# Routing of an MoE kernel: slot masks ahead of the block table, a small list for the first weight rows, closing parts in every group

**Trace summary.** One profiled execution on the slowest core, in us unless ns is written; L12 is line 12 of the kernel. 1 busy time (PEld: TensorE's weight loads), 2 busy tenths in 40 slices (PEclk: granted clock), 3 DMA queues, 4 the chain that ended last, 5 costly groups with the idle time before them and its releaser, 6 DMA issues.

```text
span 293.6 us, 6041 instructions
## 1 busy us (share of the span) xinstructions
PE 275.6 (94%) x1422; PEld 221.5 (75%) x1423; DVE 158.9 (54%) x322; ACT 145.0 (49%) x298; POOL 110.0 (37%) x94
## 2 busy tenths in 40 slices
PE   6999999999999999999999999899999999999950
PEld 2977887777677788888888888678888788787730
DVE  0893653988996777536435534853647433232310
ACT  2716624323486777537446636844847343433320
POOL 0000000002217254753745554465464555554430
PEclk9999999999999999999999999999999999999996
DMA  7995111005998999999995896596566666657252
GB/s 231 410 368 214 71 38 72 37 2 71 259 384 260 281 295 230 275 289 284 232 287 114 162 279 115 110 301 123 89 130 91 129 109 117 105 109 113 38 71 36
DMA packets 17494, 50.88 MB, mean 173 GB/s; under 512 B 3536, under 2 KB 3536, under 8 KB 17424
## 3 DMA queue, kind: packets, MB, share of 16 engines
q0 software_dynamic: 9744, 22.61, 41.4%
q1 hardware_dynamic: 7136, 25.81, 24.1%
q10 hardware_dynamic: 576, 2.10, 1.9%
HBM read 35.75 MB, written 16.85 MB: 179 GB/s over the span
## 4 chain that ended last, share of the span: by engine, by line
PE 75%; DVE 10%; ACT 4%; issue 3%; DMA 3%; DVEq 1%; POOLq 1%; SPq 0%; ACTq 0%
PE bank L929 22%; PE bank L931 21%; PE bank L930 21%; PE bank L1017 5%; DMA wcond<-cond_w 3%; PE bank L994 3%; DVE w_lo L642 2%; PE bank L955 1%; DVE z_lo L793 1%; ACT w_hi L431 1%; POOLq L93 1%; DVE acond L789 0%; DVE wc_lo L604 0%; ACT L454 0%; ACT o_sb L468 0%
## 5 line engine op out<-in xcount | busy, mean ns | idle before, releaser
L1202 POOL DMA_INDIRECT out_rows<-o_sb,row_i x34 | 55.0, 1618 | 37.6 <-issue 24.6
L929 PE MATMUL bank<-w_hi,x_hi 128*128 (+1 forms) x152 | 63.2, 416 | 0.3 <-issue 0.3
L931 PE MATMUL bank<-w_hi,x_lo 128*128 (+1 forms) x152 | 59.5, 391 | 0.0
L930 PE MATMUL bank<-w_lo,x_hi 128*128 (+1 forms) x152 | 59.4, 391 | 0.0
L1185 POOL DMA_INDIRECT xg<-y_rows,row_i x39 | 40.7, 1044 | 45.1 <-DVE acond L808 36.4
L642 DVE TENSOR_TENSOR w_lo<-raw,w_hi (+1 forms) x72 | 45.5, 685 | 9.7 <-ACT w_hi L431 9.1
L454 ACT ACTIVATE bcond<-bank 128x256 f32<-128x256 f32 x46 | 17.7, 384 | 53.0 <-PE bank L931 53.0
L468 ACT COPY o_sb<-bank 128x512 f32<-128x512 f32 x46 | 26.8, 583 | 33.6 <-PE bank L931 33.6
L793 DVE TENSOR_TENSOR z_lo<-bank,z_hi 128x256 fp32r<-128x256 f32 x46 | 19.3, 421 | 40.5 <-ACT z_hi L458 38.9
L431 ACT CAST w_hi<-raw (+1 forms) x72 | 39.6, 619 | 2.9 <-issue 2.5
L929 PE MATMUL bank<-w_hi,z_hi 128*128 (+1 forms) x92 | 37.3, 405 | 3.8 <-DVE z_lo L793 3.8
(11 more groups left out here) (158 smaller groups left out, 378.6 us busy)
## 6 DMA issues: line engine op xcount, KB each, us to landing
raw<-weights SPq DMA_DIRECT2D x24, 768.0 KB, 7.2
y_rows<-y_sb SPq DMA_DIRECT2D x8, 256.0 KB, 2.0
out_rows<-o_sb POOLq DMA_DIRECT2D x8, 256.0 KB, 7.5
xT<-x_t ACTq DMA_DIRECT2D x3, 512.0 KB, 8.0
xg<-y_rows,row_i POOLq DMA_INDIRECT x39, 4.2
out_rows<-o_sb,row_i POOLq DMA_INDIRECT x34, 5.0
xT<-x_t SPq DMA_DIRECT2D x1, 512.0 KB, 7.4
wcond<-cond_w SPq DMA_DIRECT2D x1, 512.0 KB, 9.5
```

The source lines that it names most:

```text
L929: mm(acc, hi(c), wh(c), start=(c == 0), stop=False)
L930: mm(acc, hi(c), wl(c), start=False, stop=False)
L931: last = mm(acc, lo(c), wh(c), start=False, stop=(c == of - 1))
L1202: pool.indirect_dma_start(out=out, out_offset=bass.IndirectOffsetOnAxis(ap=row_i[:, b:b + 1], axis=0), in_=o_sb[:, b % OUTS], in_offset=No ...
```

**Old kernel.**

| what | value |
|---|---|
| median of three runs (lowest to highest) | 295.54 us (295.44 to 295.66) |
| profiled execution | 295.37 us, span 293.6 us |
| TensorE (PE) busy | 275.6 us, 94% |
| VectorE (DVE) busy | 158.9 us, 54% |
| ScalarE (ACT) busy | 145.0 us, 49% |
| GpSimd (POOL) busy | 110.0 us, 37% |
| TensorE idle just before its second products, released by `z_lo` | 3.8 us in 6 waits, longest 1.0 us |

**Reference program.**

```python
h = cond(x)                              # x @ W.T + 2 * LoRA, with 2 of 8 language experts per token
scores = sigmoid(h @ gate_w.T) + bias    # 1024 tokens, width 512
topk_w, topk_idx = top_k(scores, 4)      # 4 of 16 experts for each token
topk_w = topk_w / sum(topk_w)
cw = sum(one_hot(topk_idx, 16) * topk_w)             # token x expert
z = silu(h @ Wg[e].T) * (h @ Wu[e].T) * cw[:, e]     # for each expert e, inner width 256
out = sum_e(z @ Wd[e].T) + shared(h)                 # shared: one more expert for all tokens
return x + out
```

**Modification.** Five things change. (1) VectorE assigns and parts the slots and builds the masks first; the block table (`count_entries`, `tabulate`, `count_groups`) moves behind `decode`, and its copy from PSUM behind three pieces of the first expert's weight split. (2) TensorE's `tables` moves from behind the fourth shared tile's first product to behind the seventh's, and `invert` runs in two halves instead of three thirds. (3) SyncE takes the weight rows of the first four experts from `first_rows`, which VectorE computes ahead of the slots. (4) VectorE reads its three registers from the table ahead of the last shared tile's `low_x`, and not behind the shared tiles. (5) ScalarE, VectorE and GpSimd get a closing part (`close`) inside every group, ahead of the group's blocks, skipped while groups follow; GpSimd's copies of the last row numbers go.

```diff
@@ SyncE
             def load(n, place):
-                row = sp.value_load(table[0:1, ROW, bass.ds(n, 1)], min_val=1, max_val=E)
+                known = isinstance(n, int) and n <= TOPK
+                row_at = first_rows[0:1, n - 1:n] if known else table[0:1, ROW, bass.ds(n, 1)]
+                row = sp.value_load(row_at, min_val=1, max_val=E)
...
-            sp.wait_ge(tables_ready, 1)
+            sp.wait_ge(first_rows_ready, 1)
             load(1, 1)
+            load(2, 2)
             sp.wait_ge(w_ready, 1)
             sp.dma_start(y_dram[0:TOK, D:YROW].rearrange("(t p) e -> p t e", p=P), w_token[:]).then_inc(w_stored, 16)
-            load(2, 2)
...
             load(RAWS + 1, 1)
+            sp.wait_ge(tables_ready, 1)
+            entries = sp.value_load(entry_count[0:1, 0:1], min_val=TOPK + 1, max_val=ENTRIES)
@@ ScalarE
-                if t == 5:
-                    number_tokens(0)
+                if t in (4, 5):
+                    number_tiles(t - 4)
                 gate(t, t % 2)
-                if t == 4:
-                    number_tiles(0)
+                if t in (4, 5):
+                    number_tokens(t - 4)
                 if t == TILES - 3:
-                    number_tiles(1)
-                    number_tokens(1)
                     fixed(1, 0, THIRD, None)
...
+            def close(g):
+
+                if g < GROUPS:
+                    with act.If(half > 0):
+                        block_steps(g * UNROLL + HEAD, g + SHARED_TURNS, HALF_GROUP)
+                        finish(g * UNROLL + (HEAD + HALF_GROUP - 1), HALF_GROUP - 1, g + (SHARED_TURNS + 1))
+                with act.If(half < 1):
+                    finish(g * UNROLL + (HEAD - 1), UNROLL - 1, g + SHARED_TURNS)
+
             def groups_from(g):
+                if g > 0:
+                    with act.If(groups < g + 1):
+                        close(g)
                 if g < GROUPS:
                     with act.If(groups > g):
                         block_steps(g * UNROLL + HEAD, g + SHARED_TURNS, UNROLL)
                         groups_from(g + 1)
 
             groups_from(0)
-            with act.If(half < 1):
-                finish(groups * UNROLL + (HEAD - 1), UNROLL - 1, groups + SHARED_TURNS)
...
@@ VectorE
+            def first_entries():
 
                 link(ts(live[:], blocks_f[:], 0.5, None, ALU.is_gt))
                 link(nc.vector.tensor_tensor_scan(nth[:], live[:], zero[:, 0:E], 0.0, ALU.add, ALU.add))
+                shape = [1, TOPK, E]
+                link(tt(below_nth[:], nth[0:1].unsqueeze(1).to_broadcast(shape),
+                        const("iota_lane", 1)[:, 1:TOPK + 1].unsqueeze(2).to_broadcast(shape), ALU.is_lt))
+                link(nc.vector.tensor_reduce(first_rows_f[:], below_nth[:], AX.X, ALU.add))
+                ts(first_rows[:], first_rows_f[:], 1.0, None, ALU.add).then_inc(first_rows_ready, 1)
...
-            after_z = {1: [order_choices], 3: [count_groups, rows_of_tables],
-                       4: [lambda: blocks_of_slots(0), lambda: blocks_of_slots(1)],
-                       5: [lambda: lanes(0, CHOICES // 4, CHOICES // 2), lambda: lanes(1, 0, CHOICES // 4)]}
+            after_z = {1: [order_choices], 3: [part_slots], 4: [lambda: blocks_of_slots(1), lambda: lanes(0, 0, CHOICES // 4)],
+                       5: [lambda: lanes(1, 0, CHOICES // 4), lambda: lanes(1, CHOICES // 4, CHOICES // 2)]}
             after_product = {0: [lambda: rank_experts(TILES // 2 - 1), choose], 1: [assign_blocks],
-                             2: [count_entries, tabulate], 3: [assign_slots, part_slots, weigh],
-                             4: [lambda: lanes(0, 0, CHOICES // 4)],
-                             5: [lambda: lanes(1, CHOICES // 4, CHOICES // 2)]}
+                             2: [first_entries, assign_slots], 3: [weigh, lambda: blocks_of_slots(0)],
+                             4: [lambda: lanes(0, CHOICES // 4, CHOICES // 2)],
+                             5: [count_entries, decode, tabulate, count_groups]}
...
                 if t == TILES - 1:
+                    dve.wait_ge(tables_ready, 1)
+                    of_step = None, None, dve.value_load(expert_at(0), min_val=0, max_val=E - 1)
+                    groups = dve.value_load(group_count[0:1, 0:1], min_val=1, max_val=GROUPS)
+                    half = dve.value_load(half_count[0:1, 0:1], min_val=0, max_val=1)
                     low_x(0, 0)
...
-                if t == TILES - 3:
+                if t == TILES - 2:
                     fixed(1, 0, HALF)
-                    decode()
-                    fixed(1, HALF, THIRD)
-                if t == TILES - 2:
-                    fixed(1, THIRD, PIECES)
+                    rows_of_tables()
+                    fixed(1, HALF, PIECES)
                     fixed(2, 0, 2 * THIRD - PIECES)
...
+            def close(g):
+                if g < GROUPS:
+                    with dve.If(half > 0):
+                        block_steps(g * UNROLL + HEAD, HALF_GROUP)
+                        low_z(g * UNROLL + (TILES + HEAD + HALF_GROUP - 1), (HEAD - 1) % 2)
+                with dve.If(half < 1):
+                    low_z(g * UNROLL + (TILES + HEAD - 1), (HEAD - 1) % 2)
+
             def groups_from(g):
+                if g > 0:
+                    with dve.If(groups < g + 1):
+                        close(g)
                 if g < GROUPS:
                     with dve.If(groups > g):
                         block_steps(g * UNROLL + HEAD, UNROLL)
                         groups_from(g + 1)
...
@@ TensorE
             shared_gate_up(3, range(DC // 2, DC)).then_inc(gu_done, 1)
-            tables()
             shared_down(2)
             for t in range(4, TILES):
 
                 inverting = t == TILES - 2
                 if inverting:
-                    invert(0, CHOICES // 3)
+                    invert(0, CHOICES // 2)
                 shared_gate_up(t, range(0, 1))
                 turn_z(t - 1, (t - 1) % 2)
                 if inverting:
-                    invert(CHOICES // 3, 2 * CHOICES // 3)
-                shared_gate_up(t, range(1, 2))
+                    invert(CHOICES // 2, CHOICES).then_inc(inverted, 1)
+                shared_gate_up(t, range(1, DC)).then_inc(gu_done, 1)
                 if inverting:
-                    invert(2 * CHOICES // 3, CHOICES).then_inc(inverted, 1)
-                shared_gate_up(t, range(2, DC)).then_inc(gu_done, 1)
+                    tables()
@@ GpSimd
-            pool.wait_ge(tables_ready, 1)
-            groups = pool.value_load(group_count[0:1, 0:1], min_val=1, max_val=GROUPS)
-            half = pool.value_load(half_count[0:1, 0:1], min_val=0, max_val=1)
             pool.wait_ge(rows_ready, 1)
             pool.wait_ge(w_stored, 16)
             for b in range(4):
                 gather(b, first=True)
             for t in range(4, TILES):
                 add_shared(t)
+            pool.wait_ge(tables_ready, 1)
...
+            def close(g):
+                end = HEAD + g * UNROLL
+                for b in range(end - 2, end):
+                    add_rows(b)
+                if g < GROUPS:
+                    with pool.If(half > 0):
+                        for b in range(end, end + HALF_GROUP):
+                            add_rows(b)
+
             def groups_from(g):
+                if g > 0:
+                    with pool.If(groups < g + 1):
+                        close(g)
...
-            for u in range(UNROLL - 2, UNROLL):
-                column_of_last(end - UNROLL + u, u)
...
-            for nth, u in enumerate(range(UNROLL - 2, UNROLL)):
-                add_last_rows(end - UNROLL + u, u, nth + 1)
```

More of the change, by code:

```diff
@@ L197, in build @@
         entry_count = sb("entry_count", [1, 1], I32)
+        below_nth = sb("below_nth", [1, TOPK, E])
+        first_rows_f = sb("first_rows_f", [1, TOPK])
+        first_rows = sb("first_rows", [1, TOPK], I32)
         total_i = sb("total_i", [1, 1], I32)
@@ L202, in build @@
         row_i = sb("row_i", [P, COLS], I32)
-        add_col = [sb(f"add_col{i}", [P, 1], I32) for i in range(4)]
         pipe = nc.sbuf_base + (-nc.sbuf_base) % 32
@@ L286, in build @@
         tables_ready = sem("tables_ready")
+        first_rows_ready = sem("first_rows_ready")
         xc_hi_ready = sem("xc_hi_ready")
@@ L294, in build @@
         rows_landed = [sem(f"rows_landed{i}") for i in range(OUTS)]
-        add_col_ready = sem("add_col_ready")
         pool_tick = sem("pool_tick")
@@ L351, in announce @@
                 sp.sem_inc(raw_ready, 1)
-            sp.wait_ge(tables_ready, 1)
+            sp.wait_ge(first_rows_ready, 1)
             load(1, 1)
+            load(2, 2)
             sp.wait_ge(w_ready, 1)
             sp.dma_start(y_dram[0:TOK, D:YROW].rearrange("(t p) e -> p t e", p=P), w_token[:]).then_inc(w_stored, 16)
-            load(2, 2)
             sp.wait_ge(w_split, 1)
             load(RAWS, 0)
```

(45 more changed lines are left out.)

**Predicted.** TensorE was taken to bound the kernel, at 94% of the span. From 295.54 us, 0.37 us came off for the closing parts, with some change either way from an about even routing stage: 295.2 us, range 293.9 to 296.8.

**Outcome.** New time over old: 1.0087, so slower.

The changed kernel takes 298.42 us (median; 297.26 to 299.7) against 295.6 us for the kernel before: 1.0087 times as long, with a 95% interval of 1.0053 to 1.0121. The forecast was 295.2 us. Each is taken against the kernel before as run in the same set (295.88 and 295.92 us in the later ones). The profiled execution took 298.33 us with a span of 296.5 us, 2.9 us more than the span of before.

What follows compares the result with a forecast made beforehand.

Steps and rivals of the forecast that it cites:

- Earlier weight loads and gathers win nothing, as TensorE waits for no transfer there.: Routing stage: starting weight loads and gathers earlier was given no gain, as TensorE waits for no transfer there.
- The routing stage comes out about even.: Routing stage: new TensorE waits of an estimated 2.4 us against 1.81 us and a few tenths more in the old order.
- the 2.4 of the forecast: Routing stage: estimated TensorE waits together, about 0.8 and 1.2 us at shared tiles six and seven, 0.4 before the first block.
- The closing parts win 0.37 us at the end.: Leaving the nested groups: VectorE idles 4.01 us but holds TensorE only 0.37 us, which the closing parts win.
- The rival: each skip over a closing part costs what leaving the groups did.: Seven skips at 4.01 us each, partly landing on TensorE: about 306 us; strongest way to slower, which got 0.24 in all.

Runs made afterwards that it cites:

- the routing alone: The changed kernel with the closing parts of ScalarE, VectorE and GpSimd put back behind the groups: 300.49 us, 1.0169 times the kernel before (1.01 to 1.0238).

**Why the prediction was wrong.**

The main cause of the slowdown is the order of transfers. The weight loads from the fifth expert's on started earlier, the fifth now ahead of GpSimd's addition of the last shared tile. Additions landed late beside them, and the gathers that stand behind the additions in GpSimd's order then held TensorE. With the fifth load held until the gather of block 4 had been issued, and all else as changed, the kernel took 296.65 us, 1.0004 times the kernel before (0.9974 to 1.0033), against 1.0087 (1.0053 to 1.0121) for the change as it was. The three loads behind moved along with it, by 3.3 to 6.3 us, so the run shows what the earlier loads cost and not what the fifth cost alone.

**"Earlier weight loads and gathers win nothing, as TensorE waits for no transfer there."** This is the step that failed. It is true that nothing was to be won; the step forgot that something could be lost. GpSimd issues gathers and additions of rows in one order, and an addition waits for the earlier ones to land. With the fifth load started at 100.88 instead of 102.96 us, the last shared addition took 7.9 us to land instead of 4.2, GpSimd's first addition of a block stood 4.14 us for it, a later one 6.08 us, the gather of block 8 was issued 5.4 us later than before, and TensorE, 0.56 us ahead at block 3, was 4.14 us behind at block 14. Its waits for gathers were 2.02 us in all, against none before, the longest 1.39 us at block 12; that gather stood behind an addition that waited for an earlier one, which took 9.6 us to land beside the eighth expert's load, started 5.7 us sooner than before. The gather of block 4 was not slowed against before (6.9 and 6.8 us to landing); it was issued 1.2 us later. The Trainium skill says on the page "DMA: Bandwidth & Descriptors", in "Queues, rings and completion order", that each DMA engine goes round the queues that have work, one packet at a time. The traces fit that, without showing the turns of the engines: the last shared addition landed in 7.9 us with the load in flight ahead of it and in 4.1 us with the load held.

Why the load came 2 us earlier is less firmly settled. SyncE starts it only when the fourth load has landed; the fourth started 0.76 us sooner (92.08 against 92.84 us), and SyncE stood 5.9 us for it instead of 7.8. In the changed kernel the store of the routing weights went behind the second load; the first gather waited for it to 86.25 us, and the third gather took 4.23 us. The DMA engines were busy for only 0.26 of 90 to 92 us and 0.40 of 92 to 94 us, where before it was 0.62 and 0.83, so the fourth load met less traffic. With only the store put back ahead of the second load the fifth started at 103.64 us, which supports this, but that kernel still took 297.34 us, 1.0037 times before (1.0003 to 1.0072). In its trace the last shared addition came at 102.64 us, GpSimd's two register reads, moved ahead of block 4's gather, left 1.20 us of idle time where back-to-back gathers have 0.30, and the gather came at 104.70 us, behind the load. TensorE waited 1.75 us for it and as long again at block 12.

**The routing stage comes out about even.** Right in outcome. Waits of 0.8 and 1.2 us were expected at the two last second products of the shared tiles; 0.74 and 0.79 us were measured. The 0.4 us expected ahead of the first block didn't come, so the waits were 1.53 us and not the 2.4 of the forecast, and TensorE was 0.59 us ahead at block 2 (100.30 against 100.89 us).

**The closing parts win 0.37 us at the end.** Right in kind, mis-sized. From the transposes of block 36 to the last row addition it was 19.54 us before and 17.92 us after, 1.62 us less. The forecast took 4.01 us of VectorE's idle time for the price of leaving the groups, though it ends on ScalarE's `z_hi` and an undisturbed block of that kernel has 1.65 us there; after, it is 1.82 us. It then counted the one wait of TensorE that the trace names, and passed over that the last two blocks stood 5.34 and 5.43 us apart where others stand 4.76, and that GpSimd's last addition followed the last product's start by 3.07 us (281.97 to 285.04), 2.55 after (285.47 to 288.02).

**The rival: each skip over a closing part costs what leaving the groups did.** It was priced at 306 us for seven skips, and something of the kind shows at one. Ahead of block 12 VectorE stood 3.51 us with nothing that the profile shows to wait for; with gathers late just then, TensorE lost little by it. With the fifth load held the same place cost 5.11 us of VectorE's time and TensorE 3.5 us between two blocks, 2.02 us of it as a wait and part of the rest as a granted clock of 0.86 and 0.79 of 2.4 GHz in the two stretches of 5 us from 155 us on, time spent in part at 1.2 GHz; TensorE had stood still before it. With the store and the register reads put right as well, a wait of 1.82 us there left the clock at 1.00 and the two blocks 2.1 us further apart. This second loss lay hidden behind the first. That it comes from the skip is inferred from its place: the idle time is in four of the six traces with skips, and not with the closing parts alone nor with the store alone put back. The Trainium skill, on the page "Runtime: NRT & Kernel Launch" in "Instruction fetch mechanics", says that a taken branch out of the instructions at hand makes the engine wait for a fetch. No run here shows that it is what happened: the changed kernel's page counts 43 packets of one instruction queue against 31 before, but the kernel with the closing parts alone has 43 too and no such idle time. Why it is this one of seven skips wasn't tried.

**What to carry to other kernels.**

When one engine issues gathers and read-modify-write additions in program order, and each addition waits for the earlier ones to land, a large load on another queue that starts a few us sooner can cost more than the work that it was to speed up: look at what stands in flight beside it, and tie it to the transfer that it must not pass. Such a tie needs both ends, since the load held to 108.10 us cost more (300.91 us, 1.0199 times before) than the load that came too early. And a wait that is taken away shows the next one: after a repair the trace is to be read again at the same place, as a smaller stall may have lain under the larger.

**What the runs showed that was not expected.**

The spacing of undisturbed blocks differs by kernel with no wait that the profile shows: 4.75 us before, 4.79 in the changed kernel and its four variants with the closing parts, 4.84 to 4.85 with the closing parts alone and with the routing alone. At 0.04 us a block that is 1.4 us over 34 blocks, before what the kernel before loses at its loop's turns. The kernel with the closing parts alone falls back by 1.8 us against the kernel before from block 0 (92.94 against 92.14 us) to block 36 (268.11 against 265.50 us), which may be why, 1.6 us quicker at the end, it measured 1.0028; what sets the spacing stays open.

GpSimd's third gather took 4.22 to 4.23 us in four kernels, and in each it ended 0.8 us behind the last of five back-to-back subtractions of VectorE that read two operands in on-chip memory. In the changed kernel, GpSimd and VectorE:

```profile
89.07 4.23 POOL L1208 DMA_INDIRECT xg<-y_rows,row_i  x1 [0.30 <-issue]
```

```profile
89.39 3.08 DVE L652 TENSOR_TENSOR w_lo<-raw,w_hi 128x512 fp32r<-128x512 f32 x5
```

With the store put back the third gather ran 1.4 us sooner, beside three such subtractions, and took 1.37 us; the fourth, beside the same five, took 0.94. So if the two engines hold each other up, it is only in some orders; which was not tried.
